# Masked cosine attention over 8192 nodes: the order of the first projections, their banks, and products of zeros ahead of them

### What is the reference?

```python
def _cos_normalize(x):
    n = jnp.linalg.norm(x, axis=-1, keepdims=True)
    return x / jnp.maximum(n, COS_EPS)
Qn = _cos_normalize(features @ Wq.T)            # 8192 x 128, from features 8192 x 256
Kn = _cos_normalize(features @ Wk.T)
raw_att = Kn @ Qn.T                             # 8192 x 8192
att = jnp.where(adj > 0, raw_att, NEG) * TEMP
att = jax.nn.softmax(att, axis=1)
prop_fea = att @ features
adj_mask = (jnp.sum(adj, axis=1) > 0).astype(features.dtype)[:, None]
prop_fea = adj_mask * prop_fea + (1.0 - adj_mask) * features
r = (1.0 - KEEP_RATIO) * prop_fea + KEEP_RATIO * features
out = _layernorm(features + r, axis=-1)
```

### Which lines change?

TensorE multiplies zeros eight times before it waits for the weights. The transposed features are loaded by halves, into four places and, for half 4, into a part of `y`; the loads of five halves stand ahead of the first adjacency chunk. Halves 0 to 3 are projected one after the other, into banks of their own (two of them banks of the scores), and half 4 after two transposes; the normalised halves 1 and 3 go to a second place. The sums of squares have two places, and before the steps begin they are made one half ahead of the normalisation. In the steps half n + 5 is projected and half n + 4 normalised and transposed; ScalarE makes the first exponentials before it packs the first adjacency chunk. The diff, cut to its core:

```diff
     PLAIN = 10
-    AHEAD = 4
+    AHEAD = 5
...
-        xt = sb("xt", [P, 2, DH, TB * P], FP32)
+        xt = sb("xt", [P, XT, DH, HK], FP32)
...
+        qkn_of = [acc_s[:, 1, :], y[:, 0:2, :].rearrange("p t d -> p (t d)")]
+        xt_4 = y[:, 2:4, :]
...
         def qk_p(h):
-            return acc[:, 0, :] if h in (1, 3) else qk_bank
+            return {1: acc[:, 0, :], 2: sc[:, 0, 0, :], 3: sc[:, 0, 1, :], 5: acc[:, 0, :]}.get(h, qk_bank)
...
-        def bank_users(h):
-            return h - 1 if h <= AHEAD else h
+        def qkn(h):
+            return qkn_of[1 if h in (1, 3) else 0]
+        def xt_of(h):
+            return xt_4 if h == 4 else xt[:, h % XT]
...
-            load_xt_half(0, 0, xt_head)
-            load_xt_half(0, 1, xt_loaded[0])
-            load_xt(1)
+            def load_xt(h):
+                sp.dma_start(xt_of(h), x_t[h // 2].rearrange("p (d c) -> p d c", d=DH)[:, :, HK * (h % 2):HK * (h % 2 + 1)])\
+                  .then_inc(xt_4_loaded if h == 4 else xt_loaded[h % XT], 16)
+            for h in range(5):
+                load_xt(h)
             load_adj(0, 0, 0)
+            sp.wait_ge(projected, 2)
+            load_xt(5)
             load_x(xs[0], 0, xs_loaded[0])
-            sp.wait_ge(projected, 2)
-            load_xt(2)
+            sp.wait_ge(projected, 3)
+            load_xt(6)
             load_adj(0, 1, 1)
-            sp.wait_ge(projected, 4)
-            load_xt(3)
+            sp.wait_ge(projected, 5)
+            sp.wait_ge(transposed, 4)
+            load_x(xs[1], 1, xs_loaded[1])
             sp.wait_ge(adj_packed, CHUNK_STEPS)
             load_adj(0, 2, 0)
-            load_x(xs[1], 1, xs_loaded[1])
...
+                h = n + 7
+                if h < STEPS:
+                    sp.wait_ge(projected, h - XT + 1)
+                    load_xt(h)
+                if n % 2 == 1:
+                    b = n // 2 + 1
+                    if 2 <= b < BLOCKS:
 
                         sp.wait_ge(split_lo, 2 * b + 2)
                         sp.dma_start(k_store[b], k_split[b % 2]).then_inc(k_stored[b % 2], 16)
...
         def _(pool):
+            nc.gpsimd.memset(ph[:, EB - 1, 0:ROWS], 0.0).then_inc(warm_set, 1)
...
-            square(0)
-            square(1)
+            for h in range(4):
+                square(h)
             split(0)
-            square(2)
             split(1)
-            act.wait_ge(adj_loaded[0], LOAD)
-            pack(0, 0, 0)
-            square(3)
-            pack(0, 0, 1)
+            square(4)
             for n in range(STEPS):
-                if n + 2 < STEPS:
-                    split(n + 2)
                 exps(n, n)
+                if n == 0:
+                    split(2)
+                    act.wait_ge(adj_loaded[0], LOAD)
+                    pack(0, 0, 0)
+                    pack(0, 0, 1)
+                if n + 3 < STEPS:
+                    split(n + 3)
...
             def normalise(h):
                 dve.wait_ge(rn_ready, h + 1)
-                wait(dve, transposed, h)
-                nc.vector.tensor_tensor(qkn.rearrange("p (a h) -> p a h", h=H),
+                wait(dve, transposed, {1: 0, 2: 1, 3: 2, 4: 3}.get(h, h))
+                nc.vector.tensor_tensor(qkn(h).rearrange("p (a h) -> p a h", h=H),
...
             sum_squares(0)
+            sum_squares(1)
             normalise(0)
-            sum_squares(1)
+            sum_squares(2)
             normalise(1)
+            sum_squares(3)
             split(0)
-            sum_squares(2)
+            split(1)
             normalise(2)
-            split(1)
-            sum_squares(3)
+            sum_squares(4)
+            normalise(3)
+            split(2)
             transpose_mask(0, 0)
             for n in range(STEPS):
+                if n + 4 < STEPS:
+                    normalise(n + 4)
                 if n + 3 < STEPS:
-                    normalise(n + 3)
-                if n + 2 < STEPS:
-                    split(n + 2)
+                    split(n + 3)
...
+            pe.wait_ge(warm_set, 1)
+            for _ in range(8):
+                nc.tensor.matmul(tr_bank, ph[:, EB - 1, 0:P], ph[:, EB - 1, 0:ROWS], start=True, stop=True)
             pe.wait_ge(w_loaded, 32)
 
             def project(h):
-                b = h // 2
-                if h == 0:
-                    pe.wait_ge(xt_head, 16)
+                if h == 4:
+                    pe.wait_ge(xt_4_loaded, 16)
                 else:
-                    pe.wait_ge(xt_loaded[b % 2], 16 * (b // 2 + 1))
-                if h >= 2:
-                    pe.wait_ge(normed, bank_users(h))
+                    pe.wait_ge(xt_loaded[h % XT], 16 * (h // XT + (h == 0 or h % XT > 0)))
+                if h >= 4:
+                    pe.wait_ge(normed, {4: 1, 5: 2, 6: 5}.get(h, h))
                 for j in range(STEP):
-                    at = (2 * (h % 2) + j) * P
+                    at = j * P
                     for d in range(DH):
-                        last = nc.tensor.matmul(qk_p(h)[:, 2 * H * j:2 * H * (j + 1)], xt[:, b % 2, d, at:at + P],
+                        last = nc.tensor.matmul(qk_p(h)[:, 2 * H * j:2 * H * (j + 1)], xt_of(h)[:, d, at:at + P],
                                                 w_t[:, d, :], start=(d == 0), stop=(d == DH - 1))
...
-                    pe.wait_ge(split_lo, bank_users(h))
+                    pe.wait_ge(split_lo, h - 1 if h <= 4 else h)
                 for a in range(2):
                     for j in range(STEP):
                         last = nc.tensor.transpose(qk_t(h)[:, HK * a + P * j:HK * a + P * (j + 1)],
-                                                   qkn[:, (2 * j + a) * H:(2 * j + a + 1) * H], ident[:])
+                                                   qkn(h)[:, (2 * j + a) * H:(2 * j + a + 1) * H], ident[:])
                 last.then_inc(transposed, 1)
...
+                    pe.wait_ge(normed, 6)
                     pe.wait_ge(split_lo, 4)
...
-            project(0)
-            project(1)
+            for h in range(4):
+                project(h)
             transpose(0)
-            project(2)
             transpose(1)
-            project(3)
-            transpose(2)
+            project(4)
             for n in range(STEPS):
                 pe.wait_ge(split_lo, max(n + 1, 2))
+                if n == 1:
+                    pe.wait_ge(normed, 4)
                 scores(n, 0, n, 0)
+                if n == 0:
+                    transpose(2)
+                    transpose(3)
                 if n >= LAG_0:
                     weighted_0(n - LAG_0, (0,))
                 if n + AHEAD < STEPS:
                     project(n + AHEAD)
                 if n >= LAG_0:
                     weighted_0(n - LAG_0, (1,))
-                if n + 3 < STEPS:
-                    transpose(n + 3)
+                if n + 4 < STEPS:
+                    transpose(n + 4)
```

More of the change, by code:

```diff
@@ L49, in adjacency_attention @@
     PLAIN = 10
-    AHEAD = 4
+    AHEAD = 5
+    XT = 4
     EB = 4
@@ L93, in adjacency_attention @@
         w_t = sb("w_t", [P, DH, 2 * H], FP32)
-        ss = sb("ss", [P, TB], FP32)
-        ss_c = sb("ss_c", [P, TB], FP32)
-        rn = sb("rn", [P, TB], FP32)
+        ss = sb("ss", [P, 2, TB], FP32)
+        ss_c = sb("ss_c", [P, 2, TB], FP32)
+        rn = sb("rn", [P, 2, TB], FP32)
         half_m = sb("half_m", [P, TB], FP32)
@@ L114, in adjacency_attention @@
         sq = acc_s[:, 0, :]
-        qkn = acc_s[:, 1, :]
+        qkn_of = [acc_s[:, 1, :], y[:, 0:2, :].rearrange("p t d -> p (t d)")]
+        xt_4 = y[:, 2:4, :]
         k_split = [acc_s[:, 2 + u, :].bitcast(FP16) for u in range(2)]
@@ L141, in k_place @@
             return kk[:, b, :] if b < 2 else k_split[b % 2]
-        w_loaded = sem("w_loaded")
+        w_loaded, warm_set = sem("w_loaded"), sem("warm_set")
         const_set, ident_set = sem("const_set"), sem("ident_set")
-        xt_head, xt_loaded = sem("xt_head"), [sem("xt_loaded0"), sem("xt_loaded1")]
+        xt_loaded, xt_4_loaded = [sem(f"xt_loaded{u}") for u in range(XT)], sem("xt_4_loaded")
         xs_loaded = [sem("xs_loaded0"), sem("xs_loaded1")]
@@ L210, in load_adj @@
                       .then_inc(adj_loaded[slot], 16)
[L212 to L217, removed]
-            load_xt_half(0, 0, xt_head)
-            load_xt_half(0, 1, xt_loaded[0])
-            load_xt(1)
+            def load_xt(h):
[3 more added lines that the diff above has]
+                load_xt(h)
             load_adj(0, 0, 0)
+            sp.wait_ge(projected, 2)
+            load_xt(5)
             load_x(xs[0], 0, xs_loaded[0])
-            sp.wait_ge(projected, 2)
-            load_xt(2)
+            sp.wait_ge(projected, 3)
+            load_xt(6)
             load_adj(0, 1, 1)
-            sp.wait_ge(projected, 4)
-            load_xt(3)
+            sp.wait_ge(projected, 5)
+            sp.wait_ge(transposed, 4)
+            load_x(xs[1], 1, xs_loaded[1])
```

(18 more changed lines are left out.)

### What does the profiler show before the change?

The page is one execution under the profiler, slowest core; times in us unless marked ns, Lnnn a source line. Parts: engine busy times, 40 slices in busy tenths (PEclk is TensorE's granted clock), DMA queues, the critical chain, the costliest instruction groups (busy, mean ns, idle before and its releaser), DMA issues.

```text
span 2076.7 us, 34260 instructions
## 1 busy us (share of the span) xinstructions
PE 2050.0 (99%) x10652; PEld 1068.4 (51%) x10652; DVE 1776.2 (86%) x2305; ACT 1643.1 (79%) x1863; POOL 138.6 (7%) x137
## 2 busy tenths in 40 slices
PE   7999999999999999999999999999999999999997
PEld 4555455454555545455554545555454554545543
DVE  6888898988889888888988889898888988888875
ACT  6777887878788787878878788787878878787874
POOL 4445000000000000000000000000000000000000
PEclk9999999999999999999999999999999999999999
DMA  8777776766767667576766767676676766667672
GB/s 191 193 195 180 147 165 138 159 145 128 166 137 163 133 150 156 128 165 136 166 134 131 164 137 165 127 167 141 133 162 134 167 135 151 144 138 166 127 162 51
DMA packets 557403, 310.21 MB, mean 149 GB/s; under 512 B 20272, under 2 KB 545584, under 8 KB 557360
## 3 DMA queue, kind: packets, MB, share of 16 engines
q1 hardware_dynamic: 556624, 309.15, 69.1%
q10 hardware_dynamic: 736, 0.52, 0.1%
HBM read 297.53 MB, written 12.06 MB: 149 GB/s over the span
## 4 chain that ended last, share of the span: by engine, by line
PE 90%; issue 4%; DVE 2%; DMA 1%; POOL 1%; ACT 1%; SPq 1%; POOLq 0%; ACTq 0%; DVEq 0%
PE acc L864 13%; PE acc L866 13%; PE acc L842 11%; PE sc L805 10%; PE sc L804 10%; PE sc L803 10%; PE acc L880 6%; PE acc L884 6%; PE acc L882 6%; PE acc L778 2%; DVE ex L531 1%; PE acc L824 1%; PE acc L823 1%; PE acc L822 1%; POOL rn L309 1%
## 5 line engine op out<-in xcount | busy, mean ns | idle before, releaser
L531 DVE SCALAR_TENSOR_TENSOR ex<-mask,ex 128x1024 f32<-128x1024 int8 x512 | 645.9, 1262 | 226.2 <-ACT ex L385 222.3
L385 ACT ACTIVATE ex<-sc 128x1024 f32<-128x1024 f32 x512 | 523.6, 1023 | 373.6 <-PE sc L805 371.8
L537 DVE TENSOR_TENSOR pl<-ex,ph 128x1024 f16<-128x1024 f32 x512 | 624.1, 1219 | 9.4 <-ACT ph L380 9.3
L374 ACT ACTIVATE packed<-raw 128x1024 int8<-128x1024 int32 x512 | 541.8, 1058 | 1.9 <-DMA raw<-adj 1.9
L380 ACT CAST ph<-ex 128x1024 f16<-128x1024 f32 x512 | 531.4, 1038 | 0.4 <-DVE ex L531 0.4
L866 PE MATMUL acc<-pl,xh 128*128 128x512 f16 x1232 | 466.9, 379 | 0.0
L864 PE MATMUL acc<-ph,xh 128*128 128x512 f16 x1232 | 466.9, 379 | 0.0
L803 PE MATMUL sc<-kk,qh 128*128 (+1 forms) x1024 | 388.1, 379 | 0.0
L804 PE MATMUL sc<-kk,qh 128*128 (+1 forms) x1024 | 388.1, 379 | 0.0
L805 PE MATMUL sc<-kk,ql 128*128 (+1 forms) x1024 | 388.1, 379 | 0.0
L880 PE MATMUL acc<-ph,xh 128*128 128x512 f16 x684 | 259.2, 379 | 2.1 <-ACT acc_s L391 2.1
(11 more groups left out here) (108 smaller groups left out, 1671.7 us busy)
## 6 DMA issues: line engine op xcount, KB each, us to landing
raw<-adj SPq DMA_DIRECT2D x1024, 256.0 KB, 4.5
x_row<-x SPq DMA_DIRECT2D x96, 128.0 KB, 3.7
xt<-x_t SPq DMA_DIRECT2D x15, 512.0 KB, 5.8
out<-y SPq DMA_DIRECT2D x60, 128.0 KB, 3.9
y<-x SPq DMA_DIRECT2D x32, 128.0 KB, 2.6
k_split<-acc_s SPq DMA_DIRECT2D x14, 256.0 KB, 5.2
kk<-k_split SPq DMA_DIRECT2D x14, 256.0 KB, 4.1
xt<-x_t SPq DMA_DIRECT2D x2, 256.0 KB, 4.2
```

Source lines behind the costliest of these rows:

```text
L374: nc.scalar.activation(packed[:, slot, g * part:g * (part + 1), :], raw[slot][:, g * part:g * (part + 1), :], ACT.Sign).then_inc(adj_packe ...
L385: nc.scalar.activation(ex[:, s % EB, :], sc[:, (s + 1) % 2].rearrange("p a n -> p (a n)"), ACT.Exp, scale=1.0 / SCALE ** 2).then_inc(exp_d ...
L531: nc.vector.scalar_tensor_tensor(both, mask[:, slot, :, STEP * pair:STEP * (pair + 1)].rearrange("p n a -> p a n"), 0.0, both, ALU.is_gt, ...
L537: nc.vector.tensor_tensor(pl[:, slot, :], ex[:, slot, :], ph[:, slot, :], ALU.subtract)\
```

### What were the times without the change?

| what | value |
|---|---|
| time, median of 3 runs (range) | 2079.34 us (2078.23 to 2079.61) |
| profiled execution: its own time, its span | 2078.5 us, 2076.7 us |
| TensorE busy (share of the span) | 2050.0 us (99%) |
| VectorE busy | 1776.2 us (86%) |
| ScalarE busy | 1643.1 us (79%) |
| GpSimd busy | 138.6 us (7%) |
| chain that ended last | PE 90%, issue 4%, DVE 2% |

### What did the forecast say?

TensorE was taken to bound the kernel; one projection and its transposes further on (2.4 us) less 0.5 us of later masking gave about 2 us gained at the start, hence 2077.3 us, range 2074.0 to 2080.0 us.

### Did it help?

About level: a run takes 0.18% less time than it did.

The changed kernel takes 2075.01 us (median of 22 runs, 2074.09 to 2078.19) against 2078.51 us (22 runs, 2076.51 to 2081.17) for the kernel before: 3.50 us less, ratio 0.9982, 95% interval 0.9976 to 0.9988. Its profiled execution took 2077.07 us (span 2075.3 us), 2 us above its median, so that trace shows less than the whole gain. A second profile of the same kernel, from a later series, is of an execution of 2075.55 us (span 2073.8 us), nearer to the median; both are shown.

The account below looks back on a forecast made before the run.

Parts of the forecast that it names:

- From 40 to 190 us TensorE is full, so the change earns only what it takes from the start.: Steady stretch: TensorE busy 149.91 of 150 us, so only its idle or slow time at the start can be gained.
- About 1.8 us from the zeros.: Kernel start: zeros bring TensorE to full pace during the weight load; first eight products fall from 3.68 towards 1.89 us.
- First scores 3 us earlier, first masking half a microsecond later, the rest comes back.: 10 to 40 us: five projections in a row fill the first gap (2.9 us idle); most of the rest returns elsewhere.
- TensorE is one projection and its transposes further on, about 2 us are gained and kept.: At the first weighted sums: 2.4 us more work done, less 0.5 us later masking, about 2 us, kept by the full stretch.
- The rival: Start: five halves' loads and late packs make first masking 4 us late, not 0.5; about 2081 us; chance of slower 0.04.

### Why the prediction came out right, with one term missing

The time lies inside the forecast range, and the direction was right. But 2077.3 us was 2.3 us too high, because a second source of gain wasn't in the sum, and the parts of the first were weighed wrongly. The range reached 3.3 us below the forecast and took in the missing gain by its width; nothing in the sum stood for it, so that part is luck.

*The main cause.* Two parts of the change carry the measured gain: the place of a store that the diff moves without much notice, and the products of zeros. Four kernels of one series add up: the kernel before took 2079.59 us; with the store moved alone it took 2077.13 us, 2.46 us less; the whole change without its zeros 2076.84 us, another 0.29 us less; the whole change 2075.00 us, another 1.84 us less. The runs of the last two don't overlap (2075.91 us and above, 2075.55 and below). The 0.29 us are what the new order of the projections, with its banks and its sums of squares ahead, adds to the moved store; the runs of these two kernels lie almost wholly over each other (2076.19 to 2078.25 and 2075.91 to 2077.23), so this gain isn't shown to exist. Whether the zeros pay as much in the old order is open. The kernel before with store and zeros, and nothing else of the change, took 2075.51 us, 0.51 us more than the whole change. But that is another series, with runs up to 2079.31 us, and the ratio to the kernel before is 0.9986 (0.9977 to 0.9995) for the two parts and 0.9975 (0.9966 to 0.9984) for the whole, a distance of about 2.3 us within intervals of 1.9 us either way. The total depends on the series too: 4.59 us in this one, 3.50 us in the first, where the kernel before was faster (2078.51 us) and the changed one the same.

*"From 40 to 190 us TensorE is full, so the change earns only what it takes from the start."* This is the step that failed. The forecast read TensorE's windows only up to 190 us and put everything behind them at nothing. From 215 to 300 us TensorE was busy for only 82.92 of 85 us in the kernel before, with one wait of 2.08 us for ScalarE's copy of the accumulators, and the trace of the kernel before told why: a 256 KB store that stood behind an adjacency chunk in SyncE's list was issued at 203.26 us and landed after 7.29 us, SyncE waited for it, the next chunk was late, the packing and the copy behind it too. The change issues that store one step earlier, at 197.81 us. With it the engine is busy for 84.88 of 85 us; with the store moved alone the wait of 2.08 us is gone as well. The sum lacked these 2 us.

*"About 1.8 us from the zeros."* Right in size: without them the changed kernel lost 1.84 us, and the first sixteen products took 6.40 us instead of 4.66. The way was not quite the one that was reckoned with. The zeros did not always bring TensorE to its full pace by the time the weights landed: in the old order with zeros the first eight real products still took 2.80 us, not 1.89, against 3.68 in the kernel before. And the sixteen products vary between executions, from 5.39 to 6.40 us without zeros and from 3.60 to 4.66 with them, so a single pair of traces doesn't give the gain. The Trainium skill, "TensorE: Matmul & The Clock Gate", section "Part 1: The HAM clock gate (the "warmup" mystery)", says that an idle array runs at 1.2 GHz and a busy one at 2.4. The pace agrees (a product of zeros took 0.449 us at the start, an equally wide one 0.22 us in the steady steps), though the granted clock's column does not show it.

*"First scores 3 us earlier, first masking half a microsecond later, the rest comes back."* Right. In the two profiles after, the first scores came 3.84 and 3.22 us earlier (15.64 and 16.26 us, against 19.48), the first masking at 22.59 and 23.20 us against 22.60, and the first weighted sums at 30.22 and 30.83 us against 30.29. In both TensorE waited 1.9 us for the normalisation of half 4 (the fifth half; the forecast called it the fourth), as foreseen: the packs now follow the first exponentials, and VectorE's mask transposition waits for them.

*"TensorE is one projection and its transposes further on, about 2 us are gained and kept."* Right in size for the start as a whole (2.13 us by the series above: 1.84 and 0.29), wrong in its cause. The lead at that point already contained the zeros' gain: without the zeros the first weighted sums began at 32.22 us instead of 30.83. The projection that comes one step earlier is worth less than 2.4 us. The last five steps of the pass, which it shortens by one projection and its transposes, took 23.40 us in the kernel before (starts of the scores, 185.61 to 209.01) and 21.59 us in the changed one (186.20 to 207.79, second profile), 1.8 us less. And the waits at the start give that back: with zeros and moved store in both, the new order starts half 7 at 33.38 us where the old one starts half 6 at 31.45, 1.93 us later, and the last wait of the pass comes at 205.21 us against 204.75. In one profiled execution half 7 waited 3.29 us for its load, and the first pass ended 0.33 us later than before (206.75 against 206.42); in the other it waited for VectorE only, and the pass ended 1.21 us earlier. That the executions of 2077 to 2078 us are those with the late load is likely, but no run that takes the late load away was made.

*The rival.* It was masking made 4 us late by the loads of five halves and by packs behind the exponentials. It did not come: the masking was 0.6 us late at most (22.59 and 23.20 us against 22.60).

### What carries over to other kernels?

Read the waits of the limiting engine over the whole span, not only where a change is meant to act: one wait of 2 us at a stage's end was worth as much as the whole rebuilt start (2.46 us against 2.13). In a list of DMA issues, look for the transfer whose landing the issuing engine waits for, and put it ahead of the bulk loads. But see who else needs that buffer: here all these stores one step later cost 60 us (2135.08 us against 2075.00), since the splits of the changed kernel run a half ahead and ScalarE then waited 56.6 us for the stores. Filling an early gap on one engine earned little here (0.29 us, not clear of the noise), as the next engines in the chain, ScalarE's packs before VectorE's mask, kept their time.

### What did the runs show of the hardware?

At the start the pace has to be read from the products' own distance, not from that column. Where TensorE waited for the weights, their landing moved the first projection's start between 4.86 and 5.75 us from execution to execution, and the sixteen products behind it differed by about 1 us between traces of the same kind. So two single traces can differ by 1 us and more at the start, without any difference in these products.
